# A recommendation tower on one core: more layer-1 tiles in split form, and GpSimd makes one difference per group

**Profiler page.** One profiled execution on the slowest core, in us unless ns is written; L12 is line 12 of the kernel. 1 busy time (PEld: TensorE's weight loads), 2 busy tenths in 40 slices (PEclk: granted clock), 3 DMA queues, 4 the chain that ended last, 5 costly groups with the idle time before them and its releaser, 6 DMA issues.

```text
span 814.7 us, 6956 instructions
## 1 busy us (share of the span) xinstructions
PE 748.2 (92%) x2352; PEld 423.0 (52%) x2352; DVE 708.2 (87%) x515; ACT 281.2 (35%) x378; POOL 482.1 (59%) x324
## 2 busy tenths in 40 slices
PE   0643999999999999999999999999999999999987
PEld 0211555555655555555655555555655555555644
DVE  1122899999999999999999999999999999999993
ACT  1000343333343443334343443334343444334442
POOL 6777788888878676787676766876876400000000
PEclk9866999999999999999999999999999999999997
DMA  4656888877777778877777778887777777875500
GB/s 120 145 139 147 206 204 205 203 191 168 167 182 178 177 174 193 201 194 163 172 175 182 182 172 187 203 193 179 161 177 181 179 175 176 198 195 121 119 0 0
DMA packets 81351, 136.14 MB, mean 167 GB/s; under 512 B 52155, under 2 KB 58734, under 8 KB 69380
## 3 DMA queue, kind: packets, MB, share of 16 engines
q1 hardware_dynamic: 71076, 133.06, 67.4%
q0 software_dynamic: 10240, 2.64, 3.2%
HBM read 128.84 MB, written 8.20 MB: 168 GB/s over the span
## 4 chain that ended last, share of the span: by engine, by line
DVE 60%; issue 17%; ACT 12%; DMA 5%; POOL 2%; PE 2%; SPq 1%; DVEq 0%; ACTq 0%
DVE zs L353 22%; ACT z_hi L270 12%; DVE z_lo L368 9%; DVE zp L360 9%; DVE z L340 8%; DVE z L343 6%; DVE top L377 3%; DVE low L373 2%; POOL emb L149 2%; DMA emb<-table,ids_sb 1%; DMA x_dram<-emb 1%; DMA near<-x_dram 1%; DMA h_dram<-act 1%; PE cur L419 1%; DMA x_dram<-x_dram 1%
## 5 line engine op out<-in xcount | busy, mean ns | idle before, releaser
L149 POOL DMA_INDIRECT emb<-table,ids_sb x320 | 481.9, 1506 | 158.9 <-issue 91.7
L270 ACT ACTIVATE z_hi<-zs 128x1024 fp32r<-128x1024 f32 (+1 forms) x128 | 162.9, 1272 | 429.2 <-DVE zs L353 429.2
L419 PE MATMUL cur<-zp,w_sb 128*128 128x512 f32 x640 | 296.8, 594 | 2.6 <-DVE zp L360 2.6
L368 DVE TENSOR_TENSOR z_lo<-zs,z_hi 128x1024 fp32r<-128x1024 f32 (+1 forms) x128 | 190.4, 1487 | 28.6 <-ACT z_hi L270 28.6
L360 DVE TENSOR_TENSOR zp<-feat_rep,hid_ps 128x1536 f32<-128x1536 f32 (+1 forms) x128 | 188.9, 1476 | 0.0
L353 DVE TENSOR_TENSOR zs<-feat_rep,hid_ps 128x1024 f32<-128x1024 f32 (+1 forms) x128 | 188.8, 1475 | 0.0
L419 PEld LDWEIGHTS cur<-zp,w_sb 128*128 128x128 f32 x640 | 119.7, 189 | 120.8 <-issue 106.3
L424 PE MATMUL cur<-z_hi,w_hi 128*128 128x512 f32 x320 | 177.8, 555 | 0.0
L405 PE MATMUL cur<-z,w_sb 117*128 117x512 f32 x256 | 122.3, 622 | 36.3 <-DVE z L340 36.3
L425 PE MATMUL cur<-z_hi,w_lo 128*128 128x512 f32 x320 | 126.5, 395 | 0.0
L340 DVE TENSOR_TENSOR z<-near,own 117x2048 f32<-117x2048 f32 x32 | 72.8, 2275 | 44.9 <-DMA near<-x_dram 44.9
(11 more groups left out here) (24 smaller groups left out, 174.4 us busy)
## 6 DMA issues: line engine op xcount, KB each, us to landing
feat_rep<-x_dram SPq DMA_DIRECT2D x32, 1280.0 KB, 8.6
hid_rep<-h_dram SPq DMA_DIRECT2D x32, 1024.0 KB, 12.7
near<-x_dram SPq DMA_DIRECT2D x32, 936.0 KB
own<-x_dram SPq DMA_DIRECT2D x32, 234.0 KB
hop<-x_dram SPq DMA_DIRECT2D x32, 234.0 KB
emb<-table,ids_sb POOLq DMA_INDIRECT x320
h_dram<-act SPq DMA_DIRECT2D x32, 128.0 KB
x_dram<-emb SPq DMA_DIRECT2D x128, 20.0 KB
```

Of the source, the lines that this page charges most:

```text
L149: nc.gpsimd.indirect_dma_start(emb[q][:, g, :], None, table, bass.IndirectOffsetOnAxis(ids_sb[:, u * FG + g:u * FG + g + 1], 0)).then_inc( ...
L270: nc.scalar.activation(z_hi[n % HI_BUFS][:, 0:SPLIT[t], :], zs[n % ZS_BUFS][:, 0:SPLIT[t], :], ACT.Copy).then_inc(hi_made, 1)
L368: nc.vector.tensor_tensor(z_lo[n % LO_BUFS][:, 0:SPLIT[t], :], zs[n % ZS_BUFS][:, 0:SPLIT[t], :], z_hi[n % HI_BUFS][:, 0:SPLIT[t], :].bitc ...
L419: last = nc.tensor.matmul(bank[:], w1_sb[:, P_AT[t] + s, :], zp[n % ZP_BUFS][:, s, :], start=t == 0 and s == 0, stop=False)
```

**Old kernel.**

| what | value |
|---|---|
| median of 3 runs | 817.58 us (813.52 to 819.26) |
| the profiled execution | 816.54 us, span 814.7 us |
| busy: PE, DVE, ACT, POOL | 748.2 (92%), 708.2 (87%), 281.2 (35%), 482.1 (59%) us |
| chain that ended last, by engine | DVE 60%, issue 17%, ACT 12%, DMA 5%, POOL 2%, PE 2% |
| L340 and L343, products z (from SBUF and SBUF) | 2275 and 1744 ns, x32 each |
| L353 zs, L360 zp (SBUF and PSUM) | 1475 and 1476 ns, x128 each |
| L368, z_lo (SBUF and SBUF) | 1487 ns, x128; 28.6 us idle before, for z_hi |
| L149, gathers, 240 to 640 us | x177, 293.2 us busy, 1657 ns each; idle 60.1 us for DMA x_dram<-emb, 48.8 us issue |

**Computes.**

```python
e  = stack([tbl_f[ids[:, f]] for f in range(39)], axis=1)        # (1024, 39, 16)
z0 = einsum('bid,bjd->bdij', e, e).reshape(B, D, 39 * 39)
cur0 = relu(einsum('bdk,kl->bld', z0, W0))                       # (B, 128, 16)
next_h, direct0 = split(cur0, 2, axis=1)                         # 64 and 64
z1 = einsum('bid,bjd->bdij', e, next_h).reshape(B, D, 39 * 64)
cur1 = relu(einsum('bdk,kl->bld', z1, W1))
z  = sum(concatenate([direct0, cur1], axis=1), axis=-1)          # (B, 192)
h  = concatenate([z, dense_ctx], axis=1)
y  = relu(relu(h @ W_top1 + b_top1) @ W_top2 + b_top2) @ W_top3
```

**Patch.** Of the five tiles of the four groups, 3, 4, 3 and 4 are split, where 2, 3, 2 and 3 were. The last split tile of each group has its difference made by GpSimd, the others by VectorE, which makes them after the next group's `zs`. GpSimd gathers four units ahead as before, but its loop now alternates 3, 2, 3 and 2 gathers with one difference, each of which waits for that group's `z_hi`. VectorE's `zs` waits for both kinds of difference of two groups before.

```diff
-SPLIT = (2, 3, 2, 3)
+SPLIT = (3, 4, 3, 4)
+DVE_LO = tuple(n - 1 for n in SPLIT)
+LO_GATHERS = (0, 3, 5, 8, 10)
...
+            def make_last_lo(u, t):
+                n, s = TJ * u + t, SPLIT[t] - 1
+                pool.wait_ge(hi_made, n + 1)
+                if n >= LO_BUFS:
+                    pool.wait_ge(split_used, n - LO_BUFS + 1)
+                nc.gpsimd.tensor_tensor(z_lo[n % LO_BUFS][:, s, :], zs[n % ZS_BUFS][:, s, :],
+                                        z_hi[n % HI_BUFS][:, s, :].bitcast(f32), ALU.subtract).then_inc(last_lo_made, 1)
+
+            pool.wait_ge(rows_made, 1)
+            for u in range(RU):
+                gather(u, 0, FG)
+            for u in range(UNITS):
+                for t in range(TJ):
+                    if u + RU < UNITS:
+                        gather(u + RU, LO_GATHERS[t], LO_GATHERS[t + 1])
+                    make_last_lo(u, t)
...
                     dve.wait_ge(lo_made, n - ZS_BUFS + 1)
+                    dve.wait_ge(last_lo_made, n - ZS_BUFS + 1)
...
-                nc.vector.tensor_tensor(z_lo[n % LO_BUFS][:, 0:SPLIT[t], :], zs[n % ZS_BUFS][:, 0:SPLIT[t], :],
-                                        z_hi[n % HI_BUFS][:, 0:SPLIT[t], :].bitcast(f32), ALU.subtract).then_inc(lo_made, 1)
+                nc.vector.tensor_tensor(z_lo[n % LO_BUFS][:, 0:DVE_LO[t], :], zs[n % ZS_BUFS][:, 0:DVE_LO[t], :],
+                                        z_hi[n % HI_BUFS][:, 0:DVE_LO[t], :].bitcast(f32), ALU.subtract).then_inc(lo_made, 1)
...
                     make_split(u, t)
+                    if t:
+                        make_lo(u, t - 1)
                     make_plain(u, t)
-                    make_lo(u, t)
-                    if u and t == 1:
+                    if u and t == 2:
                         sum1(u - 1)
                 if u + 2 < UNITS:
                     sum0(u + 2)
+                make_lo(u, TJ - 1)
...
                     for s in range(SPLIT[t]):
+                        if s == DVE_LO[t]:
+                            pe.wait_ge(last_lo_made, n + 1)
```

**After the run.** The edit cost 8.1% of the run time.

The changed kernel takes 882.88 us (878.4 to 884.91), the kernel before 816.15 us beside it: a ratio of 1.0812, 95% interval 1.0784 to 1.0839. That is 67 us slower. Ratios are of fast runs alone; one of the ten runs of the kernel in which VectorE's difference reads an operand from PSUM was slow (822.58 us), and its median of 813.0 us is 811.79 us without that run.

What follows compares the result with a forecast made beforehand. GpSimd, held up beside VectorE's SBUF work and given four differences, was to bound the kernel: 28 units at 24.3 us, the last four at 22.1 us and 92 us outside, about 860 us. Predicted 858 us, between 800 and 888 us.

Steps and rivals of the forecast that it cites:

- The mechanism on GpSimd's side: GpSimd's gathers are held up by VectorE work with both operands in SBUF: 0.94 us alone, 4.16 beside first-layer products, 2.37 beside z_lo.
- The mechanism on VectorE's side: GpSimd's four added differences a unit will also make VectorE's z_lo and z wait; no size given.
- the term that failed: GpSimd's stream of gathers and added differences, taken at 24.3 us a unit for 28 units.
- the price of the added differences: Four differences on GpSimd: at 0.6 us each with a 0.3 us gap 22.9 us a unit, at half that rate 25.3 us.
- a unit before: In the kernel before, a unit of the steady stretch takes about 22.6 us, with VectorE setting the pace.
- the time outside: Time of the run outside the units, taken as 92 us.
- Gathers tied to the groups: The new order ties products, gathers and x stores to GpSimd, which had 3.4 us of slack; no cost given.
- The gains: TensorE saves 0.56 us a unit; the later difference can remove VectorE's two 0.42 us pauses, leaving about 22.1 us.
- The way to the other side: Gathers fall between VectorE's SBUF operations, stalls shrink, GpSimd fits under 22.1 us: about 799 us; faster by over 1%, chance 0.18.

**Why the prediction was right, and where its sum was off.**

**The outcome and its main cause.** I forecast 858 us, slower, and it was 882.88. The main cause is that VectorE and GpSimd shut each other out when both read their operands from SBUF. With every instruction of the changed kernel kept, but VectorE's differences reading one operand from PSUM, the kernel took 813.0 us: 70 of the 93 us that lie between the changed kernel and the same kernel without GpSimd's differences (789.47 us). Most of the other 23 us is the pacing told below: with the waits of GpSimd's loop kept but no difference made there, the kernel took 810.78 us. It takes both engines' work to make the loss: gathers alone also stand still beside VectorE (1853 ns each in the 789.47 us kernel), and there VectorE never waits. The Trainium skill, "SBUF — State Buffer", section "Who interferes with whom", says that a VectorE instruction with two SBUF inputs contends with a GpSimd instruction that reads SBUF, and one with at most one SBUF input, outside the modes in which VectorE uses two ports, does not; this pair of runs agrees, 882.88 against 813.0 us.

**The mechanism on GpSimd's side.** I said that gathers stand still beside VectorE's work with both operands in SBUF, and that this and four more differences would overfill GpSimd. Right: in the steady stretch GpSimd waits for `z_hi` only 18.6 us of 400, and a gather takes 1597 ns with the clash and 1128 ns where only the layer-0 products still clash. With half of the gathers the same differences cost little: 803.27 us, 14 us over the kernel without them.

**The mechanism on VectorE's side.** I wrote that `z_lo` and `z` would wait too, in one clause and without a price. This is half of the loss in the steady stretch. Against the run without GpSimd's differences a unit is 25.3 - 21.7 = 3.6 us longer: VectorE's own instructions are longer by 0.59 us (`z`, 2869 for 2275 ns in the stretch), 2 x 0.29 us (`z_lo` of three tiles, 2027 for 1741) and 2 x 0.34 us (`z_lo` of two, 1551 for 1208), together 1.85 us, and it stands idle (400 - 374.4) / 15.8 = 1.6 us, for `z_hi` (14.3 us of the stretch), for GpSimd's difference (8.2 us) and for a load (3.0 us). Four differences a unit that nobody waits for, added to the kernel before, cost 41 us, nearly all of it in this way.

**The size of the term that failed.** I took 24.3 us a unit for GpSimd's stream; it was 25.3 us by the gathers and 25.5 us by the starts of the products `z`. The step that was mis-sized is the price of the added differences, for which I took a middle between 0.6 us and 1.2 us each, with no row that showed it. Alone, one takes 1.28 us, above the dearer end. In the stretch the four took 91.4 / 15.8 = 5.8 us a unit and the idle time before them 1.4 us, most of it for `z_hi`: 7.2 us where I had put 5.0. The gathers with their gaps took 18.4 us where I had put 19.3, so a part of the miss cancelled. The mean also hides uneven units: ten of 28 were caught by a gather that stood still for 6.41 us behind `z_lo` and both products, and they last 28.3 to 32.2 us. One that lasts 28.3 us is 6.5 us over the 21.8 us of a unit without GpSimd's differences, and of these 2.8 us are longer instructions of VectorE and 3.4 us its waits, for GpSimd's difference, for `z_hi` and for a load.

Two more terms of the sum were off, against each other. I took 22.6 us for a unit before, by the gathers; by the products `z` it was 22.9 us, which leaves 816.5 - 32 x 22.9 = 84 us outside the units and not 92. In the changed kernel 28 units at 25.5 us for 24.3 are 34 us more than the sum, and the time outside was 12 us less; the sum, about 860 us, missed by 23 us. That the miss is no larger is in part luck.

The Trainium skill, "GPSIMD Engine Reference", section "3.1 Elementwise — side-by-side cycle accounting", gives about 2.6 cycles an element for a `tensor_tensor` and reckons its cycles at 1.2 GHz. For such a difference, an estimate from that page is 512 x 2.6 / 1.2 = 1.1 us; the trace's 1.28 us is near it.

**Gathers tied to the groups.** I named this without a number. It is real and second in size: the changed loop of GpSimd with its waits, but without the differences, took 810.78 us against 789.47 us with free gathers. SyncE waits for the gathers 253.5 us of 400, and VectorE waits 9.8 us for `z_hi` and 5.9 us for `near`, where it never waited.

**The gains.** I said that TensorE would gain 0.56 us a unit and that VectorE, without its pauses, would come down to 22.1 us. Both gains came, and a little larger: without GpSimd's differences a unit takes 21.7 us (21.8 us by the starts of the products `z`) with VectorE never idle, and TensorE is busy 727.2 us for 748.2, 0.66 us less a unit. The 22.1 us didn't follow from my own 22.6 us less two pauses of 0.42 us, which is 21.8 us. The 26 us so won were really there, under a loss of 93 us.

**The way to the other side.** I had the gathers fall between VectorE's operations at a chance of 0.18. It did not come: a gather fell behind three VectorE instructions in ten of 28 units and made the next difference late. In the changed kernel GpSimd had next to no slack to take that up.

**What to carry to other kernels.**

Before moving work from VectorE to GpSimd, add up VectorE's instructions with two SBUF operands. Here GpSimd stood still beside them, in its indirect gathers too, and each difference moved (1.28 us against 0.53 us on VectorE) could shut VectorE out in turn. It was 33 us cheaper to leave the differences on VectorE with free gathers (850.1 us), and neither kernel was as fast as the one before. Where the work must go to GpSimd, an operand of VectorE that can lie in PSUM took the clash away here (813.0 us, with other values in `z_lo`), and gathers that run ahead should not be tied to the pace of the groups.

**What the runs showed beyond the forecast.**

Whether a waiting GpSimd instruction gets in between two VectorE instructions with both operands in SBUF went, in these traces, by what VectorE did before. Where VectorE's followed one another directly, it mostly did not. In the run without GpSimd's differences, GpSimd's and VectorE's timelines show it:

```profile
318.07 6.43 POOL L151 DMA_INDIRECT emb<-table,ids_sb  x1 [0.30 <-issue]
```

```profile
318.07 1.74 DVE L380 TENSOR_TENSOR z_lo<-zs,z_hi 128x1536 fp32r<-128x1536 f32 x1
319.74 2.28 DVE L352 TENSOR_TENSOR z<-near,own 117x2048 f32<-117x2048 f32 x1
321.94 1.75 DVE L355 TENSOR_TENSOR z<-near,hop 117x1536 f32<-117x1536 f32 x1
```

The gather ends at 324.50, 0.8 us after the third. A difference of GpSimd can fare the same, as in the kernel with half of the gathers, where VectorE's `z_lo` starts at 325.49 without a wait:

```profile
325.27 6.99 POOL L160 TENSOR_TENSOR z_lo<-zs,z_hi 128x512 fp32r<-128x512 f32 x1
```

Where VectorE's instruction had itself been held up, the GpSimd instruction behind it got in. The `z_lo` at 299.40 us in the changed kernel had waited 1.48 us for `z_hi`; GpSimd's difference gets in at its end, `z` takes 3.38 us, and the gather begun at 302.46 us gets in at the end of that. Over the eight traces, with GpSimd waiting where one such VectorE instruction ended and the next followed, it got in all 91 times when the first had waited or been held up, and was passed over 216 of 241 times when it had not. Why, stays open.

With VectorE making all differences, every group of its tensor instructions is some 60 ns longer in the stretch from 240 to 640 us (`zs` of three tiles 1803 ns, against 1737 ns in the run without GpSimd's differences), although nothing runs on GpSimd but gathers. Their starts are no further apart (1.67 us from a `zs` of three tiles to the next instruction, as in that run), so this costs nothing; no run explains it.
